# First block of a fused four-layer kernel: attention started at the first qkv tiles, generators inside the loop, one score product for two tokens

**Trace summary.** How to read it: one execution, slowest core, us unless ns; L and a number is a source line. 1 busy time by engine, 2 the same in 40 slices (tenths; PEclk the granted TensorE clock), 3 DMA queues, 4 the chain that set the end, 5 groups by cost and what they waited for, 6 DMA issues and landing times.

```text
span 537.3 us, 14339 instructions
## 1 busy us (share of the span) xinstructions
PE 405.8 (76%) x6129; PEld 285.9 (53%) x6129; DVE 301.1 (56%) x1152; ACT 129.6 (24%) x230; POOL 90.7 (17%) x173
## 2 busy tenths in 40 slices
PE   4599947675777767542999978668699937987797
PEld 3555627565776666532345855345436724455437
DVE  6544157697863447877436765787540163476311
ACT  1021112100101122110233002676322304573230
POOL 3100401111011001100002323601201113042102
PEclk9997556656556767655699668679889958799799
DMA  9704610000000000000000030000000000000001
GB/s 211 157 1 113 129 30 4 4 4 3 5 4 4 4 4 2 3 2 1 0 0 2 1 86 1 0 1 2 2 1 1 1 0 0 1 2 2 0 1 44
DMA packets 9214, 11.24 MB, mean 21 GB/s; under 512 B 5240, under 2 KB 7936, under 8 KB 9072
## 3 DMA queue, kind: packets, MB, share of 16 engines
q1 hardware_dynamic: 7948, 9.67, 7.9%
q10 hardware_dynamic: 1204, 0.66, 0.6%
HBM read 9.22 MB, written 1.11 MB: 19 GB/s over the span
## 4 chain that ended last, share of the span: by engine, by line
PE 63%; DVE 23%; issue 8%; ACT 3%; POOL 2%; DMA 0%; SPq 0%; DVEq 0%; POOLq 0%; ACTq 0%
PE ps L264 11%; PE ps L265 9%; PE ps L367 8%; PE ps L524 5%; PE ps L277 5%; PE ps L686 5%; PE ps L342 3%; PE ps L579 3%; PE ps L428 2%; PE ps L542 1%; PE ps L566 1%; PE ps L425 1%; PE ps L353 1%; DVE fcol L756 1%; DVE xn L881 1%
## 5 line engine op out<-in xcount | busy, mean ns | idle before, releaser
L1346 POOL TENSOR_TENSOR x<-x,delta 128x144 f32<-128x144 f32 x48 | 23.7, 495 | 184.1 <-DVE delta L1051 124.7
L264 PE MATMUL ps<-xmT,w 128*128 128x512 f32 (+1 forms) x60 | 35.8, 681 | 10.4 <-DVE xmT L902 10.4
L524 PE MATMUL ps<-kexp 9*32 9x16 f32 x2048 | 29.7, 206 | 13.6 <-issue 13.6
L686 PE MATMUL ps<-w,hT 128*128 128x144 f32 (+1 forms) x240 | 38.5, 325 | 0.0
L686 PEld LDWEIGHTS ps<-w,hT 128*128 128x128 f32 (+1 forms) x240 | 35.7, 219 | 2.3 <-issue 2.2
L1320 ACT ACTIVATE hT<-ps 128x512 f32<-128x512 f32 (+1 forms) x30 | 17.9, 596 | 76.9 <-PE ps L265 76.9
L524 PEld LDWEIGHTS ps<-kexp 9*32 9x32 f32 x2048 | 27.9, 145 | 16.0 <-issue 15.5
L277 PE MATMUL ps<-M,ident 64*64 64x64 f32 (+31 forms) x128 | 16.7, 256 | 25.7 <-DVE M L759 25.7
L277 PE MATMUL ps<-W,ident 64*64 64x66 f32 x128 | 19.4, 293 | 21.6 <-DVE W L759 21.1
L1210 ACT COPY qkv<-ps 128x432 f32<-128x432 f32 x24 | 12.2, 519 | 93.6 <-PE ps L265 93.6
L265 PE MATMUL ps<-xmT,w 128*128 128x512 f32 (+1 forms) x60 | 34.1, 653 | 0.0
(11 more groups left out here) (184 smaller groups left out, 859.3 us busy)
## 6 DMA issues: line engine op xcount, KB each, us to landing
kexp<-rot_w_dram SPq DMA_DIRECT2D x1, 2560.0 KB, 18.7
w<-fc_w_dram SPq DMA_DIRECT2D x6, 360.0 KB, 6.0
hT<-ada_w_dram SPq DMA_DIRECT2D x3, 540.0 KB, 6.2
wq<-qkv_w_dram SPq DMA_DIRECT2D x3, 270.0 KB, 5.5
x<-x_in_dram ACTq DMA_DIRECT2D x1, 576.0 KB, 7.5
out_dram<-x SPq DMA_DIRECT2D x2, 288.0 KB, 2.4
v_scratch<-vexp SPq DMA_DIRECT2D x8, 64.0 KB, 1.8
EG<-v_scratch SPq DMA_DIRECT2D x2, 256.0 KB, 4.6
```

The source lines that it names most:

```text
L264: pe.matmul(dst, lhs(0, k0), rhs(0, k0), start=True, stop=False)
L524: mm = pe.matmul(ps[TOK * c:TOK * c + TOK, t % 2, m * HEADS:(m + 1) * HEADS], qz[row, t % 2, col:col + QZW], kt[row, tok, :], start=tau == ...
L686: mm = pe.matmul(ps[:, FC2_BANK[t % 2], 0:D], hT[0:rows, m, t * P:(t + 1) * P], w2[0:rows, s, m, :], start=m == 0, stop=m == MC - 1)
L1346: g.tensor_tensor(x[:, t, :], x[:, t, :], delta[:, t % 4, :], ALU.add).then_inc(done, 1)
```

**Timings so far.**

| | before |
|---|---|
| median of 3 runs | 538.2 us (537.71 to 538.98) |
| the profiled execution, its time | 539.18 us |
| its span, first to last instruction | 537.3 us |
| mean granted clock of TensorE | 0.765 of 2.4 GHz |
| busy: TensorE, VectorE, ScalarE, GpSimd | 76%, 56%, 24%, 17% |
| first chain products of the attention loop | 72.83 us |
| fc1 of the first block | 255.59 us |

**Computes.**

```python
# layer 0, attention (n sequences, t tokens, H = 16 heads of DH = 9)
attn = jnp.einsum('nthd,ntkd->nthk', q * scale, k)      # softmax over k
out = jnp.einsum('nthk,ntkd->nthd', attn, v)
# blocks: x += gate * attention(modulate(layernorm(x)));  x += gate * mlp(modulate(layernorm(x)))
# layer 2
U, _ = jnp.linalg.qr(P)                                  # P 144 x 64
A[:, iu, ju] = v; A[:, ju, iu] = -v                      # v = silu(cond) @ W.T + b, 64 x 64
z = x @ U;  x = x + (z @ expm(A) - z) @ U.T
```

**Patch.** Four things are changed, all in block 0. First, only tiles 0 to 3 of qkv, with three chain steps, stand ahead of the attention loop; tiles 4 to 7 go into its steps 0 and 1, and the second half's transposes go behind qkv(1). Second, modulations, gates by sequence, generators and gate spreading move from before the loop into its steps 2, 3 and 4 (`beside_heads`); the exponential's stages start at step 5, two of them in that step. The rotation weights are loaded to the gate buffers of blocks 1 and 2 and to `EF` and `EG` instead of `kexp`, in three transfers. Third, a unit of two tiles holds two tokens of a pair as channels 0 to 8 and 16 to 24 of one 32-row square: `qkv_out` writes them there by three copies, and a score product takes both tokens at once, 64 products a tile instead of 256. q is transposed for two tiles at even steps, k at odd ones. GpSimd clears the padded buffers (6144 columns) at the start. Fourth, the stages of a tile are spaced one step further apart, `split_v` stands at step t+3 instead of t+1, in four buffers, and waits for values of an earlier step. The loop keeps its 14 steps of three chain steps each; five chain steps fewer are done by its end.

```diff
-CH_START, CH_QKV, CH_MOD, CH_GATES = 3, 1, 3, 1
+CH_START, CH_L1 = 3, 0
+EXPM_AT = {5: (0,), **{e + 4: (e,) for e in range(2, EXPM)}}
...
+            sp.dma_start(rotw0, rot_w[:, :, 0:2048]).then_inc(ld_rot[0], 16)
+            for kc in range(2):
+                sp.dma_start(rotw1[kc], rot_w[:, kc, 2048:4096]).then_inc(ld_rot[1], 16)
...
-                for t in range(QKV_FIRST[n]):
-                    if t == (1 if n == 1 else 0):
+                for t in range(QKV_FIRST[n] if n else HT):
+                    if t == (1 if n == 1 else 0) and n or n == 0 and t == 2:
                         ln_transpose(2 * n, 1)
                     project_qkv(t)
-                    if n == 0 and t >= HT:
-                        chain(CH_QKV)
-                if n == 0:
-
-                    pe.wait_ge(ld_const, 16 * 5)
-                    pe.wait_ge(qkv_sb, T)
-                    gates_by_sequence(0)
-                    modulation(1)
-                    gates_by_sequence(1)
-                    rotation_generators()
-                    modulation(2)
-                    gates_by_sequence(2)
+                    if n == 0 and t >= 1:
+                        chain(1)
...
-                    for m in range(HEADS):
-                        for tau in range(2):
-                            tok = m // 2 * 4 + tau * 2 + m % 2
-                            col = tok * QZW + HEADS * (1 - tau)
-                            for c in range(B):
-                                row = slice(TOK * c, TOK * c + DH)
-                                mm = pe.matmul(ps[TOK * c:TOK * c + TOK, t % 2, m * HEADS:(m + 1) * HEADS],
-                                               qz[row, t % 2, col:col + QZW], kt[row, tok, :],
-                                               start=tau == 0, stop=tau == 1)
+                    for i in range(HEADS):
+                        pair = HEADS * e + i
+                        for c in range(B):
+                            row = slice(TOK * c, TOK * c + TOK)
+                            mm = pe.matmul(ps[row, t % 2, i * HEADS:(i + 1) * HEADS],
+                                           qz[row, u % 2, pair * TOK:(pair + 1) * TOK],
+                                           kd[row, u % 2, pair * HEADS:(pair + 1) * HEADS], start=True, stop=True)
...
+                def beside_heads(st):
+
+                    if st == 2:
+                        pe.wait_ge(ld_const, 16 * 5)
+                        pe.wait_ge(qkv_sb, T)
+                        gates_by_sequence(0)
+                        modulation(1)
+                        rotation_generators(0)
+                        rotation_generators(1)
+                    elif st == 3:
+                        gates_by_sequence(1)
+                        modulation(2)
+                        gates_by_sequence(2)
+                    elif st == 4:
+                        pe.wait_ge(gseq_sb, NB)
+                        pe.wait_ge(ada_sb, NB)
                         for i in range(T):
                             spread_gates(i)
-                            chain(share(CH_GATES, i, T))
+
+                for st in range(0 if n else ATT0):
+                    chain(1)
+                    if st < 2:
+                        project_qkv(HT + 2 * st)
+                    if 0 <= st - 6 < T:
+                        head_project(st - 6)
+                    if 0 <= st - 2 < T:
+                        head_scores(st - 2)
+                    chain(1)
+                    if st < 2:
+                        project_qkv(HT + 2 * st + 1)
+                    beside_heads(st)
+                    for e in EXPM_AT.get(st, ()):
+                        expm(e, 0)
                     chain(1)
                     if 0 <= st - 5 < T:
-                        head_project(st - 5)
-                    if 0 <= st - 1 < T:
-                        head_scores(st - 1)
-                    chain(1)
-                    if 0 <= st - 1 < EXPM:
-                        expm(st - 1, 0)
-                    chain(1)
-                    if 0 <= st - 4 < T:
-                        head_values(st - 4)
+                        head_values(st - 5)
+                    if st == 5:
+                        expm(1, 0)
...
-                def split_v(t):
-
-                    v.wait_ge(v_padded, t + 1)
-                    if t >= 3:
-                        v.wait_ge(o_ps, t - 2)
...
+                def split_v(i):
+
+                    u, tau = divmod(i, 2)
+                    v.wait_ge(v_padded, i + 1)
+                    if u >= 2:
+                        v.wait_ge(o_ps, 2 * u - 2)
...
-                    if st == (T if n else T + 2):
+                    if st == (T if n else T + 3):
                         ln_stats(2 * n + 1, 0)
...
+                        a.copy(dst[:, :, HEADS * tau:HEADS * tau + DH], src[:, 0])
+                        dst = kpad[:, u].rearrange("p (h d) -> p h d", d=TOK)
+                        a.copy(dst[:, :, HEADS * tau:HEADS * tau + DH], src[:, 1])
+                        a.copy(vraw[:, t, :], ps[:, QKV_BANK[n][t], 2 * D:QKV]).then_inc(qkv_sb, 1)
...
+            link(g.memset(kexp_flat[:, 0:KD0], 0.0))
+            g.sem_inc(pads_zero, 1)
```

More of the change, by code:

```diff
@@ L198, in fused_blocks @@
         QKV_BANK = [[4 + t % 3 if t < QKV_FIRST[n] else 7 for t in range(T)] for n in range(NB)]
-        SPREAD_BANK = [2 + i % 3 if i < T else i % 2 for i in range(NB * T)]
+        SPREAD_BANK = [5 + i % 2 if i < T else i % 2 for i in range(NB * T)]
         O_BANK = (2, 3, 3)
@@ L343, in spread_gates, with rotation_generators @@
                           gsb[:, i // T, :], start=True, stop=True).then_inc(gate_ps, 1)
[L346 to L356, removed]
-                        chain(1)
+            def rotation_generators(r):
+                pe.wait_ge(ld_rot[r], 16 * (1 + r))
+                for kc in range(2):
+                    k = C + 1 - kc
+                    for q in range(B):
+                        w = rotw1[kc] if r else rotw0[:, kc]
+                        mm = pe.matmul(ps[32 * q:32 * q + 32, 3 + r, :], sT[0:k, kc, :], w[0:k, q * 512:(q + 1) * 512],
+                                       start=kc == 0, stop=kc == 1)
+                mm.then_inc(v_ps, 1)
             def pair_products(banks, lhs, rhs, steps):
@@ L418, in ln_transpose @@
                 if i == 1:
[L419 removed]
+                    if h:
+                        pe.wait_ge(ex_act, 3 + SQUARINGS)
                     pe.wait_ge(sub_done, T)
@@ L538, in head_values @@
-                    for j in range(8):
+                    for m in range(8):
                         for tau in range(2):
@@ L1070, in mlp_norm, with beside_heads @@
                         modulate(2 * n + 1, 0)
[L1072 to L1089 removed]
+                def beside_heads(st):
+                    if st == 2:
+                        v.wait_ge(ld_const, 16 * 5)
+                        v.tensor_scalar(kscale[:], kmask[:], gb[:, 2:3], None, ALU.mult)
+                        v.tensor_scalar(kbias[:], kmask[:], gb[:, 3:4], None, ALU.mult)
+                        modulation(1)
+                    elif st == 3:
+                        modulation(2)
+                    elif st == 4:
                         v.wait_ge(ld_v, 32)
@@ L1096, in _ @@
                         link(ins)
-                    elif st - 1 < EXPM:
-                        expm(st - 1)
+                for st in range(0 if n else ATT0):
+                    chain(1)
+                    if st < T:
+                        if st % 2 == 0:
+                            split_q(st // 2)
+                        else:
+                            split_k(st // 2)
+                    if 0 <= st - 3 < T:
+                        shift_scores(st - 3)
+                    chain(1)
+                    if 0 <= st - 4 < T:
+                        normalise_probs(st - 4)
+                    if 0 <= st - 6 < T:
+                        gate1(st - 6)
+                    if 0 <= st - 3 < T:
+                        split_v(st - 3)
+                    chain(1)
+                    beside_heads(st)
+                    for e in EXPM_AT.get(st, ()):
+                        expm(e)
+                    if st == 5:
+                        expm(1)
                     mlp_norm(st)
@@ L1292, in _ @@
                 for st in range(0 if n else ATT0):
-                    if st == 0:
+                    if 0 <= st - 3 < T:
+                        exponential(st - 3)
+                    if st == 2:
+                        gates_by_sequence(0)
+                        for r in range(2):
+                            a.wait_ge(v_ps, r + 1)
+                            a.copy(vsb[:, r, :], ps[:, 3 + r, :]).then_inc(v_sb, 1)
+                    elif st == 3:
+                        gates_by_sequence(1)
+                        gates_by_sequence(2)
+                    elif st == 4:
                         for i in range(T):
                             gates_by_token(i)
```

(14 more changed lines are left out.)

200 lines of the change are left out of this document (87 added, 113 removed).

**Forecast.** TensorE and VectorE hand over to each other, neither full. Loop terms 41 + 62 + 62.5 + 51.5 put fc1 at 217, 38 us earlier; 5 come back behind it, net 33: 538.2 becomes 505, range 490 to 518.

**Outcome.** Run time went down by 8.1%.

The changed kernel takes **493.34 us** (median of 10 runs, 491.24 to 496.61) beside 537.22 for the kernel before (10 runs, 535.01 to 538.98): the ratio is 0.919, 95% interval 0.917 to 0.922, a gain of 43.9 us. The profiled execution has a span of 490.9 us against 537.3. The forecast was 505: in range, but with a gain of 33 it was 11 us short. In some executions a kernel takes over 1.5% longer than in its fastest one; the medians and gains in this document leave those out.

The account below looks back on a forecast made before the run.

Parts of the forecast that it names:

- The front: Work ahead of the attention loop: the first loop chain step starts at 41 us instead of 72.83, gain about 32.
- Steps 0 to 4: First five attention loop steps, with the moved qkv, modulations, gates and generators: 62 us, TensorE binding steps 2 to 4.
- Steps 5 to 9: Loop steps with exponential, values and scores: 50 us for 5 to 8, 12.5 for 9; VectorE binds 6 and 7.
- The score tile: Score products of one tile in the loop: 64 products, about 1.0 us, no gap inside; bounds 0.6 and 1.9.
- split_v: VectorE's 17.8 us wait for values in the loop would go, as they are issued a step earlier.
- Steps 10 to 13: Last four loop steps, with LayerNorm and the last exponential: 11.5 each for 10 and 11, then 15.5 and 13; 51.5 us.
- Behind fc1: From the first block's fc1 on: five chain steps done later, in the two MLPs, give 5 us back.
- the third rival: TensorE, less idle in the loop, has the high clock more often; generators, gates, modulations halve: 14 less, 491; chance 0.13.
- The second rival: Clock stays low from qkv to fc1, so squarings and values take longer: 517 us; chance 0.18.
- The fourth: Loop not shortened: scores were hidden behind VectorE, steps 5 to 9 keep 84.7 us: 527; chance 0.05.
- the fifth: Slower: the 64 new score products run one after another, 13 us a tile, kernel near 600 us; chance 0.03.

Follow-up runs that it names:

- the one edit: Kernel before with v in four buffers instead of three, so split_v waits for values of an earlier loop step: 524.8 us, ratio 0.983.
- The parts done in the kernel before: Kernel before with half the score products (519.36 us alone) and four buffers of v (524.8 alone); both together 509.97 us, ratio 0.953.

**Why the prediction was right, and where it was not.**

**The front: right.** The loop's first chain step was said at 41 and came at 39.6. GpSimd's clear was to be 5.5 us and free: it took 5.22, and the next due work began at 13.58 after 2.96 us of idling, as early as before. Part of the 41 is luck, as two terms were off in opposite directions: the second modulation ended at 32.3 instead of 35, largely because the transposes ahead of it took 1.91 us and not 3.7, and the last chain round trips with qkv under them took 7.3 us instead of 6.

**Steps 0 to 4: right in sum, 62 said, 61.4 measured** (15.7, 18.0, 13.5, 14.2). TensorE bound steps 2 and 3 as said, but of step 4 only half: VectorE's share of its chain of waits is 6.9 us. The run with the moved work put back shows what the sum means: without it these steps take 42.1, so the move alone is worth 14.2 of the 43.9 us, not the 33 by which the loop starts earlier.

**Steps 5 to 9: 62.5 said** (its own terms add to 63), **59.8 measured**, most of the difference in step 5, 13.5 said and 11.0 measured. The term that failed is TensorE's: of the two exponential products, put at 3.6 each, the second took 2.08, at a granted clock of 1.00 where the first had 0.50, and the 2 us of waits added on top were 0.9 of TensorE's idle time. VectorE, busy for 10.43 of 11.0 and alone on the chain of waits, holds this step, which the forecast summed as TensorE's.

**The score tile: right in direction, wrong in size.** The prediction put it at 64 records and 1.0 us with no gap inside; it has 128, takes 1.3 to 1.9, 1.7 on average (13.7 by 8), and one tile still shows a gap of 1.82. This is the mistake of unit told above. It cost the forecast little, since a tile in the loop mostly lies beside the chain's wait, as at 101.59. That the gaps depend on the count was right: doubling the products brought back 13.4 us of them.

The Trainium skill (Runtime: NRT & Kernel Launch, Instruction fetch mechanics) says that crossing a block of 256 instructions is mostly hidden. For bursts of 256 small products with their weight loads the runs do not agree (13.6 and 15.5 us of gaps in eight tiles); for bursts of half the length they do (0.2 and 2.1). Whether fetching is what the gaps are was not tried by itself.

**split_v: right that it is on the path.** 9.3 us were won by the one edit and 11.9 lost by its undoing (8.7 and 11.0 at fc1), out of a wait of 17.8.

**Steps 10 to 13: 51.5 said, 50.2 measured.** VectorE waited 1.6 us for GpSimd's rstd.

**Behind fc1: the step that failed.** Said: 5 us longer. Measured: 1.8 shorter. The price of the chain steps came as told: the second MLP's fc1 was 3.2 us longer where 3.5 was said. But the clock was taken as unchanged, and in these two executions it was higher ahead of that: the first MLP up to the second block's qkv took 60.8 us instead of 63.3, and that block's attention 67.7 instead of 71.6; what follows the second MLP's fc1 took 1.3 more. Over the kernels told above this part is on average 1 us longer and not 1.8 shorter, so 4 of the 5 us did not come. That the chain steps' new place is the reason for the clock is not shown: four buffers of v alone brought the attention to 67.0. Of the 13.4 us by which the span is shorter than forecast, 6.0 lie in front of fc1 (217 against 211.03), 6.8 behind it, and 0.6 in rounding its 38.6 to 38.

**The rivals.** The measured time is near that of the third rival, 491, but its reason did not hold where it was put: steps 2 to 4, with generators, gates and modulations, ran at 0.57, 0.50 and 0.50, and took what the forecast gave them. The higher clock came later, in work that the change does not touch. The second rival, a low clock up to fc1, is out: the granted clock was 0.78 in steps 0 and 1 and 0.85 in step 10. The fourth is out by the runs that halve and double the scores, the fifth by the tile's 1.3 to 1.9 us.

The Trainium skill (TensorE: Matmul & The Clock Gate, Loop structure matters more than you think) warns that waits between products leave TensorE cold. In these windows idleness does not order the clock: steps 3 and 4, TensorE busy 24.0 of 27.7 us, had 0.50 with no wait over 1.7 us, and steps 0 and 1, qkv tiles between chain waits, busy 12.25 of 15.7, had 0.78. The 12 us of the second rival did not come.

**What stays open.** The three parts undone one by one cost 23.0, 11.9 and 14.2, 49.1 us together, against 43.9 for the whole; at fc1 in the traces it is 24.7, 11.0 and 12.0, 47.7 together, against 44.6. The parts done in the kernel before give 24.9 for two. The difference of 3 to 5 us is no more than the intervals of the three leave room for, and the runs do not place it. The wider spacing of the stages and the three transfers of the rotation weights were not tried by themselves. Why the first MLP and the second block's attention were granted more clock is not shown either: with statistics in step 10 the same products had less of it, by a shift of 2.6 us.

**What to carry to other kernels.**

Where two engines hand a serial chain to each other, a chain step costs its round trip wherever it stands unless other work of the waiting engine lies inside it. Fill such waits with moved work, but count the round trips that stay: 29.8 us of moved work won 10.5 here. Then move the chain steps themselves from places where they hold the path (the end of the loop, 2 us and more each) to places under long products; four of them brought another 5.5 us. And count records and code products in one unit before a ratio of the two goes into a sum.

**What was not expected of the hardware.**

A float32 product of 32x16 appears as two records with a weight load each, 1024 for 512 in the code. A burst of 256 such records a tile left 13.6 to 15.5 us of gaps in eight tiles, one of 128 only 0.2 to 2.1: far more than in proportion.

One and the same stretch, the second block's attention from qkv to fc1, took 71.6 us before, 67.7 in the changed kernel, 69.4 with statistics in step 10, 67.5 with four chain steps out, 66.9 with the moved work put back, and 67.0 in the kernel before with four buffers of v. A gain of 2 or 3 us ahead of it can be lost there, as with the statistics, or grow (8.7 us at fc1 were 12.5 at the end with four buffers of v), so an edit has to be judged at fc1 in the trace as well as by the end.
